# Attention tokens normalised in transposed layout on GpSimd, in place of transposes of xn on TensorE

### What is the reference?

```python
n = layernorm(x)                                     # (8, 256, 512), no gain, no bias
q, k_new, v_new = n @ wq.T, n @ wk.T, n @ wv.T
k, v = concat([ctx, k_new], 1), concat([ctx, v_new], 1)   # 512 keys per batch
x = x + tanh(g_xattn) * (softmax(q @ k.T / sqrt(512)) @ v) @ wo.T
h = layernorm(x)
scores = softmax(h @ gate_w.T)                       # 64 experts, top 8 kept
# per group of 8 experts: soft = softmax of the kept weights, scalar = their sum
hg = h + soft @ mask_up_w[g].T
x = x + tanh(g_ffn) * sum_g scalar_g * (silu(hg @ gate_proj[g].T) * (hg @ up_proj[g].T)) @ down_proj[g].T
```

### What was edited?

From batch 2 on, the tokens of x are read a second time, transposed, from an added input `x_t` into `xt_raw`, which lies over the last two token tiles of `xres`. The mean and the reciprocal deviation of all tokens are stored to memory once (`store_moments`) and read back per batch, broadcast over the 128 partitions (`load_moments`) into `moments`, which lies over the third-last tile of `xres`. GpSimd subtracts and multiplies in place (`norm_rows`), ScalarE makes the high part (`norm_high`) and GpSimd the low part (`norm_low`). The three overlaid tiles of `xres` are loaded again at the begin of iteration 7. Batches 0 and 1 are handled as before.

```diff
...
         self.second = b == 1
         self.next = b is None or b + 1 < B
         self.back = b is None or b >= 1
+        self.ahead = b is None or 1 <= b < B - 1
         self.route = b is None or b >= 2
         self.stack = b is None or b >= 3
...
         self.first_pass = self.s == 0
-def layer_program(nc, x, ctx_nat, ctx_t, w_qkvo, w_gate_up, w_down, mask_up, gate_t, inv_map, gains, out):
+def layer_program(nc, x, x_t, ctx_nat, ctx_t, w_qkvo, w_gate_up, w_down, mask_up, gate_t, inv_map, gains, out):
     with ExitStack() as stack:
         def sem(name):
             return stack.enter_context(nc.semaphore(name))
...
         always = Zone((nc.sbuf_base + 31) // 32 * 32)
         xres = always("xres", [P, NT, D], F32)
+        xt_raw = nc.alloc_sbuf_tensor_at("xt_raw", [P, DT, S], F32, offset=always.at - width([P, ST, D]))
+        moments = nc.alloc_sbuf_tensor_at("moments", [P, 2, S], F32, offset=always.at - width([P, ST + 1, D]))
         ident = always("ident", [P, P], F32)
         group_mask = always("group_mask", [STACK, P], F32)
         stats_x = always("stats_x", [P, NT, 6], F32)
...
         tl_dram = nc.dram_tensor("token_sums_l", (P, 4, 2, N // 2), F32, kind="Internal").ap()
         soft_dram = nc.dram_tensor("soft_stacks", (STACK, 2, N), F32, kind="Internal").ap()
         scal_dram = nc.dram_tensor("scals", (NT, 2 * HALF_G, P), F32, kind="Internal").ap()
+        moments_dram = nc.dram_tensor("moments_rows", (2, NT * P), F32, kind="Internal").ap()
         a_dram = nc.dram_tensor("a_stacks", (2 * PAIRS, STACK, 3 * P), F32, kind="Internal").ap()
         s_x0 = [sem(f"x0_in_{t}") for t in range(ST)]
...
         s_ctxt_in, s_ctx_in = sem("ctxt_in"), sem("ctx_in")
         s_w_hi, s_w_lo = sem("w_hi_done"), sem("w_lo_done")
         s_gain = sem("gain_ready")
+        s_stats, s_moments_out, s_moments_in, s_xt_in, s_late_x = map(
+            sem, ("stats_ready", "moments_stored", "moments_in", "xt_in", "late_x_in"))
+        s_centred, s_scaled = sem("xt_centred"), sem("xt_scaled")
         s_const, s_ident = sem("const_steps"), sem("ident_ready")
         s_gate_hi, s_gate_lo, s_gate_in = sem("gate_w_hi"), sem("gate_w_lo"), sem("gate_w_in")
         s_norm = sem("norm_steps")
...
             sp.dma_start(xres[:, 2 * ST:NT, :], x_tiles[:, 2 * ST:NT, :]).then_inc(s_xr, 16)
             sp.dma_start(mu_raw[:], mask_up).then_inc(s_mu, 16)
+            def store_moments():
+                sp.wait_ge(s_stats, 1)
+                for which, source in enumerate((mv[:, :, 0], rstd[:])):
+                    sp.dma_start(moments_dram[which].rearrange("(t p) -> p t", p=P), source,
+                                 allow_slow_non_contiguous=True).then_inc(s_moments_out, 16)
+
+            def load_moments(b):
+                for which in range(2):
+                    row = moments_dram[which, b * S:(b + 1) * S].unsqueeze(0)
+                    sp.dma_start(moments[:, which], row.broadcast_to([P, S])).then_inc(s_moments_in, 16)
+
+            def load_xt(b):
+                sp.wait_ge(s_stats, 1)
+                if b > 2:
+                    sp.wait_ge(s_xnt_lo, 2 * b)
+                sp.dma_start(xt_raw[:], x_t[b]).then_inc(s_xt_in, 16)
+
             def store_x2(r, hi, lo):
                 tokens = slice(r * S, (r + 1) * S)
                 sp.wait_ge(s_x2_lo, 2 * r + 2)
...
                     sp.dma_start(f32(into[:, part]), source).then_inc(s_x_in[order], 16)
             for b in range(B):
+                if b == 1:
+                    store_moments()
+                    load_xt(2)
+                    sp.wait_ge(s_moments_out, 32)
+                    load_moments(2)
+                if 2 <= b < B - 1:
+                    load_xt(b + 1)
+                    load_moments(b + 1)
+                if b == B - 1:
+                    sp.wait_ge(s_xnt_lo, 2 * B)
+                    sp.dma_start(xres[:, NT - ST - 1:NT, :], x_tiles[:, NT - ST - 1:NT, :]).then_inc(s_late_x, 16)
                 if b == B - 1:
                     sp.wait_ge(s_piece_out, 32 * PIECES)
                     load_weights(quads[0])
...
             nc.gpsimd.memset(we_t[E:P], 0.0).then_inc(s_const, 1)
             pool.wait_ge(s_const, 5)
+            def norm_rows(b):
+
+                pool.wait_ge(s_xt_in, 16 * (b - 1))
+                pool.wait_ge(s_moments_in, 32 * (b - 1))
+                for j in range(2):
+                    at = slice(2 * j, 2 * j + 2)
+                    nc.gpsimd.tensor_tensor(xt_raw[:, at], xt_raw[:, at],
+                                            moments[:, 0:1].broadcast_to([P, 2, S]), ALU.subtract).then_inc(s_centred, 1)
+                for j in range(2):
+                    at = slice(2 * j, 2 * j + 2)
+                    pool.wait_ge(s_centred, 2 * (b - 2) + j + 1)
+                    nc.gpsimd.tensor_tensor(xt_raw[:, at], xt_raw[:, at],
+                                            moments[:, 1:2].broadcast_to([P, 2, S]), ALU.mult).then_inc(s_scaled, 1)
+
+            def norm_low(b):
+                for j in range(2):
+                    at = slice(2 * j, 2 * j + 2)
+                    pool.wait_ge(s_xnt_hi, 2 * b + j + 1)
+                    nc.gpsimd.tensor_tensor(xnt_lo[:, at], xt_raw[:, at], f32(xnt_hi[:, at]),
+                                            ALU.subtract).then_inc(s_xnt_lo, 1)
+
             def context_lo(b):
                 pool.wait_ge(s_kc_hi, b + 1)
                 for k in range(DT):
                     last = nc.gpsimd.tensor_tensor(kt_lo[:, k, 0:S], ctxt_raw[:, k], f32(kt_hi[:, k, 0:S]), ALU.subtract)
                 last.then_inc(s_kc_lo, 1)
+                if Parts(b).ahead:
+                    norm_rows(b + 1)
                 pool.wait_ge(s_vc_hi, b + 1)
                 for t in range(ST):
                     last = nc.gpsimd.tensor_tensor(v_lo[:, t, :], ctx_raw[:, t], f32(v_hi[:, t, :]), ALU.subtract)
                 last.then_inc(s_vc_lo, 1)
+                if Parts(b).ahead:
+                    norm_low(b + 1)
             pool.wait_ge(s_gate_hi, 1)
             nc.gpsimd.tensor_tensor(gate_w[:, :, 1, :], gate_raw[:], f32(gate_w[:, :, 0, :]), ALU.subtract).then_inc(s_gate_lo, 1)
...
                 for j in range(2):
                     hi_of(s_xnt, s_xnt_hi, 2 * b + j + 1, xnt_hi[:, 2 * j:2 * j + 2, :], bank[2 + j][:])
+            def norm_high(b):
+                for j in range(2):
+                    at = slice(2 * j, 2 * j + 2)
+                    eng.wait_ge(s_scaled, 2 * (b - 2) + j + 1)
+                    nc.scalar.copy(xnt_hi[:, at], xt_raw[:, at]).then_inc(s_xnt_hi, 1)
+
             def out_hi(b, stored=None):
                 if stored is not None:
...
                     token_exp(r)
                 for t in range(ST):
                     hi_of(s_v, s_v_hi, 2 * b + t + 1, v_hi[:, ST + t, :], bank[6 + t][:])
+                if part.ahead:
+                    norm_high(b + 1)
                 if not part.next:
                     for n, group in enumerate((GROUP_A, GROUP_B, GROUP_C)):
                         weight_high(quads[0], n, group)
...
                                          scale=SCALE, accum_out=row_sum[:, t:t + 1]).then_inc(s_exp, 1)
                 if part.route:
                     weights_copy(r)
-                if part.next and not part.first:
-                    norm_hi(b + 1)
                 if b in (5, 6):
                     piece_high(2 * (b - 5))
                     piece_high(2 * (b - 5) + 1)
...
                 n = ST * b + t
                 row = xres[:, bass.ds(n, 1), :]
+                if n == NT - ST - 1:
+                    dve.wait_ge(s_late_x, 16)
                 dve.wait_ge(s_y, n + 1)
                 nc.vector.scalar_tensor_tensor(out=row, in0=bank[first + t][:], scalar=out_coef[:, t:t + 1], in1=row,
                                                op0=ALU.mult, op1=ALU.add).then_inc(s_x1, 1)
...
                     route_scalars(b - 3)
                     route_shares(b - 3)
                     route_stack(b - 3)
-                if part.next and not part.first:
-                    norm_apply(b + 1)
                 if part.back:
                     out_lo(b - 1)
                 if part.route:
...
                         norm_lo(1)
                 if b in (5, 6):
                     piece_sums(2 * (b - 5) + 1)
-                if part.next and not part.first:
-                    norm_lo(b + 1)
                 if part.stack:
                     dve.wait_ge(s_scal_out, 16 * (b - 2))
                 if part.back:
...
                 if part.first:
                     dve.wait_ge(s_xr, 16)
                     norm_stats(2 * ST, NT)
+                    nc.vector.tensor_copy(scrap[:], rstd[:, 0:1]).then_inc(s_stats, 1)
                     constants()
             def constants():
...
                 if part.route:
                     pe.wait_ge(s_v_lo, 2 * b + 1)
                     pe.wait_ge(s_we, r + 1)
-                    if part.next:
```

(4 more changed lines are left out.)

### What did one profiled run look like?

How to read it: one execution, slowest core, us unless ns; L and a number is a source line. 1 busy time by engine, 2 the same in 40 slices (tenths; PEclk the granted TensorE clock), 3 DMA queues, 4 the chain that set the end, 5 groups by cost and what they waited for, 6 DMA issues and landing times.

```text
span 1057.6 us, 14596 instructions
## 1 busy us (share of the span) xinstructions
PE 1047.7 (99%) x5428; PEld 894.7 (85%) x5428; DVE 748.4 (71%) x1315; ACT 390.9 (37%) x651; POOL 616.6 (58%) x546
## 2 busy tenths in 40 slices
PE   9999999999999999999999999999999999999998
PEld 9989989998988788878888878888888888888887
DVE  7874655676678788788789998766566566565565
ACT  5333324334434434243335333333333333332331
POOL 2012102122435976768788978768777677677661
PEclk9999999999999999999999999999999999999999
DMA  9212225255786315124223552683321220221202
GB/s 324 86 41 100 61 50 150 65 130 147 239 245 210 116 36 55 68 77 36 91 86 111 86 137 92 216 257 115 115 75 48 76 74 29 75 75 48 75 27 80
DMA packets 114341, 111.66 MB, mean 106 GB/s; under 512 B 20960, under 2 KB 96736, under 8 KB 114272
## 3 DMA queue, kind: packets, MB, share of 16 engines
q1 hardware_dynamic: 113840, 110.58, 35.9%
q10 hardware_dynamic: 432, 0.17, 0.1%
HBM read 79.07 MB, written 31.65 MB: 105 GB/s over the span
## 4 chain that ended last, share of the span: by engine, by line
PE 89%; DVE 7%; DMA 1%; issue 1%; SPq 1%; ACT 0%; POOL 0%; DVEq 0%; POOLq 0%
PE bank L85 37%; PE bank L1729 33%; PE bank L1540 9%; PE bank L1735 3%; PE bank L1559 2%; PE bank L1743 2%; DMA x2t<-x2l 1%; DVE tmp L1376 1%; DVE a_stack L1367 1%; PE bank L1714 1%; PE bank L1611 1%; DVE a_stack L1365 1%; DVE a_tmp L1359 1%; SPq L484 1%; DVE tmp L1402 1%
## 5 line engine op out<-in xcount | busy, mean ns | idle before, releaser
L1729 PE MATMUL bank<-x2t,wgu_hi 128*128 128x512 f32 x1144 | 353.0, 390 | 0.0
L672 POOL TENSOR_TENSOR wgu_lo<-wgu_raw,wgu_hi 128x768 fp32r<-128x768 f32 (+2 forms) x143 | 221.8, 1558 | 87.2 <-ACT wgu_hi L825 84.7
L1729 PEld LDWEIGHTS bank<-x2t,wgu_hi 128*128 128x128 f32 x1144 | 214.9, 188 | 44.3
L1729 PE MATMUL bank<-x2t,wgu_lo 128*128 128x512 f32 x572 | 224.2, 392 | 1.2 <-DVE tmp L1434 0.8
L825 ACT CAST wgu_hi<-wgu_raw 128x512 fp32r<-128x512 f32 (+1 forms) x129 | 93.8, 728 | 223.5 <-PE bank L1735 186.2
L1383 DVE TENSOR_TENSOR xres<-xres,bank 128x512 f32<-128x512 f32 x175 | 119.6, 683 | 47.7 <-PE bank L85 47.2
L85 PE MATMUL bank<-wd_hi,at_second 128*128 128x512 f32 x336 | 130.8, 389 | 0.0
L1729 PEld LDWEIGHTS bank<-x2t,wgu_lo 128*128 128x128 f32 x572 | 107.4, 188 | 24.4 <-issue 2.4
L644 POOL TENSOR_TENSOR kt_lo<-ctxt_raw,kt_hi 128x256 fp32r<-128x256 f32 x32 | 23.4, 762 | 136.8 <-ACT kt_hi L833 136.8
L85 PE MATMUL bank<-wd_hi,at_first 128*128 128x512 f32 x256 | 99.8, 390 | 0.4 <-DVE xres L1383 0.4
L1376 DVE TENSOR_TENSOR tmp<-tmp,scalars 128x512 f32<-128x512 f32 x88 | 89.6, 1018 | 4.4 <-DMA scalars<-scals 1.4
(11 more groups left out here) (222 smaller groups left out, 2270.0 us busy)
## 6 DMA issues: line engine op xcount, KB each, us to landing
wgu_raw<-in_w_gate_up SPq DMA_DIRECT2D x43, 512.0 KB, 4.1
wd_raw<-in_w_down SPq DMA_DIRECT2D x22, 512.0 KB, 5.1
a_stacks<-a_stack SPq DMA_DIRECT2D x22, 192.0 KB, 1.9
a_stack<-a_stacks SPq DMA_DIRECT2D x22, 192.0 KB, 3.9
ctxt_raw<-in_ctx_t SPq DMA_DIRECT2D x8, 512.0 KB, 11.4
ctx_raw<-in_ctx SPq DMA_DIRECT2D x8, 512.0 KB, 8.5
x<-x_raw SPq DMA_DIRECT2D x8, 512.0 KB, 7.8
sums_raw<-x SPq DMA_DIRECT2D x16, 256.0 KB, 3.6
```

The source lines that it names most:

```text
L672: last = nc.gpsimd.tensor_tensor(wgu_lo[:, part], raw_of(quad)[:, part], f32(wgu_hi[:, part]), ALU.subtract)
L1729: last = nc.tensor.matmul(out_bank[:], stationary, moving, start=begins and n == 0, stop=n == len(pairs) - 1, skip_group_check=True)
```

### How long did it take before?

| | |
|---|---|
| time, median of 3 runs | 1058.28 us (1057.55 to 1059.07) |
| span of the profiled execution | 1057.6 us |
| TensorE (PE) busy | 1047.7 us, 99% |
| VectorE (DVE) busy | 748.4 us, 71% |
| ScalarE (ACT) busy | 390.9 us, 37% |
| GpSimd (POOL) busy | 616.6 us, 58% |
| granted TensorE clock | 1.000 |
| a_stacks store, from issue to landing, median of 22 | 1.9 us |

### Did it help?

Slower: a run takes 2.0% more time than it did.

The changed kernel takes 1078.84 us (median of 4 runs, 1075.9 to 1083.5), against 1058.49 us of the kernel before on the same chip: the ratio is 1.0198, with a 95% interval of 1.0171 to 1.0225. It is slower by about 20 us. The four runs differ in the granted clock too: 1075.9 and 1077.6 us at a mean of 0.992, 1080.0 us (the profiled one) at 0.990, 1083.5 us at 0.989.

The account below looks back on a forecast made before the run. TensorE was taken to bound the attention stage, busy for all of 296 us. The terms -5.9 + 16 + 2 + 1 gave about +13 us, taken as +11 for partly overlapping stores: 1069 us, range 1053 to 1077.

Parts of the forecast that it names:

- removing the transposes gives 0.98 us in each of six iterations: Attention stage, batches 2 to 7: TensorE loses the xn transposes, six times 0.98 us, 5.9 us off the time.
- TensorE waits 16 us in b = 1: At b = 1's probability transposes: TensorE arrives at 70.6 us, exponentials end by 86.5, so it waits about 16 us.
- two stores of 2,048 four-byte elements each take about 20 us: Moments' way to memory, ready at 54 us: 10 us for one store, 20 for two, so stored at 76.
- restarting costs up to 2 us: TensorE after its wait in b = 1: slower in its first microseconds, costing 1 to 2 us; 2 in the sum.
- The 2 us taken off at the end: Total: +13 us if the two stores run one behind the other, taken as +11 as they may overlap in part.
- GpSimd has room for the new work: Read in b = 3: GpSimd idles 4.23 us before v_lo; six operations come, 5.1 us ahead of v_lo, 2.5 behind.
- the token load ahead of the x2 stores in b = 6: DMA queue in b = 6: the extra token load stands ahead of the x2 stores and costs 1 us more.

### Why the prediction had the right direction and the wrong size

The main cause of the measured outcome: the moments went to memory in two stores of four-byte elements, of which the second landed 19.3 us after its issue. Batch 2's tokens could not be scaled before that. ScalarE, which runs in order, had the casts of those tokens ahead of the exponentials of b = 1, so TensorE stood still for 15.7 us and then worked some 5 us at half clock. Two kernels that both keep GpSimd's low parts off VectorE's sums show it: with the moments turned by TensorE and stored as 16 rows of 512 bytes, which landed in 1.4 us, TensorE waited 0.2 us in b = 1 and the kernel took 1055.9 us; with the four-byte stores it took 1073.7.

- That removing the transposes gives 0.98 us in each of six iterations: right. The iterations in which nothing new waited (b = 2 to 4) are 0.9 us shorter. The kernel that stores the moments in rows and keeps GpSimd's low parts off VectorE's sums has a span of 1052.5 us, 5.1 us under the kernel before, in its profiled execution.
- That TensorE waits 16 us in b = 1, with the store as first link: right, 15.7 us measured. Luck had a part in the number. The links were foreseen at 76 us (stored), 79 (broadcast), 84.3 (scaled), 86.5 (exponentials), and lay at 73.4, 79.2, 84.1, 86.0: the stores came 2.6 us early, and the broadcast took 5.8 us instead of 3.
- That two stores of 2,048 four-byte elements each take about 20 us, 10 for one, an estimate from what stood behind one such store in the kernel before: 19.3 us measured, but not in equal parts (14.8, then 4.9 more), and the count of elements isn't what sets it. With 256 elements each the second store landed after 18.2 us, and without the token load beside it after 16.0 us, about 8 us for each of the two, all their packets being through within 1 us. Why such a store completes late was not tried; a candidate is that neighbouring elements share a piece of memory. The Trainium skill, "DMA: Bandwidth & Descriptors", section "Anatomy of one DMA", says of DMAs issued by GpSimd that the fixed cost of about 2 us is mostly completion latency, as the semaphore's descriptor waits for the data to be written, above all in HBM. The stores here are issued by SyncE; the idle queue up to 70 us agrees with a late completion, and the size here is the measured 8.0 us, not 2. Its "Specifications" put read-modify-write below 512 B: the four-byte elements lie below it, and the rows of 512 bytes, which landed in 1.4 us, do not. No run here tries a size between.
- That restarting costs up to 2 us: a little low. b = 1 grew by 17.5 us; with 15.7 of wait and 0.9 saved, 2.7 us are left for the half clock.
- The 2 us taken off at the end, from a sum of +13 to a forecast of +11, "as they may overlap in part": the wrong way. Together the two stores took the 20 us that the sum already had (19.3), and nothing came off.
- The step that failed: that GpSimd has room for the new work, read from b = 3 and carried to all iterations, with nothing put down for what this work does to VectorE. GpSimd had time, but in b = 5 and 6 its low parts ran while VectorE summed pieces in SBUF, each of two sums took 1.4 to 1.5 us instead of 0.42, and TensorE waited 1.9 us in each iteration for the top-8 result behind them. With GpSimd held until four sums were done they took 0.42 us again and the two waits fell from 3.9 to 1.3 us. The Trainium skill, "SBUF — State Buffer", section "SBUF: two separate sides", calls the pair of ports that these two engines share an exclusive lock, which a VectorE operation with two SBUF inputs needs too when GpSimd's operation reads SBUF. The sums, with both inputs in SBUF, agree, and VectorE's subtractions from PSUM stayed at 0.69 us beside GpSimd.
- The second size that was off is the token load ahead of the x2 stores in b = 6, priced at 1 us. It went with 3.6 us of wait of TensorE and a stretch at 0.63 of the clock in the profiled execution. It varies: with that order unchanged ScalarE's wait for the store was 2.9 to 7.35 us in five profiles, and TensorE waited in one of them only. Moving the load behind the stores took ScalarE's wait to 1.3 us, but brought GpSimd's scaling into the time of VectorE's sums, and the kernel took 1080.1 us.

In the profiled execution b = 5 and 6 took 7.7 us more than before: 3.9 of top-8 waits and 3.6 behind the x2 store, less 1.8 saved; the remaining 2.0 us are an estimate of what the lower clock cost. Forecast were -2.0 + 1, so 8.7 us are missing there. With the 2 us wrongly taken off at the end this makes 10.7 us, about the distance of 9.8 from 1069 to 1078.8.

Still open: whether the idea, mended, beats the kernel before. Its best form here has a ratio of 0.9993 with 0.9976 to 1.001. Its ten runs spread from 1054.3 to 1061.3 us, while the kernel before stayed within 1057.0 to 1059.4 at a granted clock of 1.000. Six of the ten had that clock too and took at most 1056.4 us, less than any run of the kernel before beside them; the other four had 0.997 or 0.998 and took 1059.0 us or more. Such a dip goes with a wait of TensorE in the traces above, and the x2 store in b = 6, whose wait varies, could be its source; the profiled execution, one of 1054.3 us, has no wait of TensorE there and can't show it.

### What carries over to other kernels?

Before moving work off a saturated engine, follow the first use: a value that takes a way through memory has to be there when an engine, running in order, reaches it, and everything that engine has behind it waits too. Turn a vector on TensorE and store it in rows rather than scatter four-byte elements: with two small transposes and a copy ahead of them, the stores landed in 1.4 us instead of 14.8 and 19.3 us. And count work moved to GpSimd not only against GpSimd's idle time, but against what VectorE does in SBUF at that moment.

### What did the runs show of the hardware that was not expected?

- A store of four-byte elements from 128 partitions, neighbours in memory, took 8.0 us to complete even for 256 elements on an otherwise idle queue, and the next one behind it 16.0 us after its issue, although the packets of both were through within about 1 us. With 2,048 elements each it was 14.8 and 19.3 us. The load behind them lands late too: 512 KB of tokens took 19.8 us behind the larger stores, 5.3 us when issued after the two small ones had landed, and 3.6 us in the kernel that stores rows.
- VectorE sums with both inputs in SBUF (128x256) went from 0.42 to 1.4 us beside a GpSimd operation that reads SBUF, about the 1.3 us that one such GpSimd operation takes. It looks like a wait for the whole operation rather than a share; no run separates the two.
